# One folding product fewer, the x1 moves taken apart, and new orders on four engines

## The diff under test

`bk` is copied by GpSimd beside Wk's transpose in `w_t`, whose parts now stand in the order Wv, Wq, Wk, bk. One product then gives both Wq Wk^T and Wq's product with bk, and ScalarE scales both into one tile `folded_w`, in which `value_w` follows; the column of the shift is now the first of the values. On SyncE the stores and loads of x1 are separate steps, and the stores of units 1 and 2 both go ahead of the load of unit 1. Seven more warm-up products stand after the second turned image, and the orders of ScalarE, VectorE and TensorE and the PSUM bank of most steps are new.

```diff
-        w_t = sb("w_t", [P, 3, C])
-        score_w = sb("score_w", [P, C + 1])
-        value_w = sb("value_w", [P, C + 1])
+        w_t = sb("w_t", [P, 3 * C + 1])
+        folded_w = sb("folded_w", [P, 2 * C + 2])
+        score_bias = folded_w[:, 0:1]
+        score_w = folded_w[:, 1:C + 1]
+        value_w = folded_w[:, C + 1:2 * C + 2]
...
# SyncE
-            move_x1(0)
-            move_x1(1)
-            move_x1(2)
+            store_x1(0)
+            load_x1(0)
+            store_x1(1)
+            store_x1(2)
+            load_x1(1)
+            load_x1(2)
...
# GpSimd
+            def bk_beside_weights():
+                pool.wait_ge(first_loaded, 16)
+                nc.gpsimd.tensor_copy(w_t[:, 3 * C:3 * C + 1], bk).then_inc(bk_beside, 1)
...
# ScalarE
-                nc.scalar.mul(score_w[:], banks[M_BANK][:, 0:C + 1], SCALE).then_inc(score_w_ready, 1)
+                nc.scalar.mul(folded_w[:, 0:C + 2], banks[M_BANK][:, 0:C + 2], SCALE).then_inc(score_w_ready, 1)
...
             score_weights()
+            normalise(0)
             score_w_first()
-            normalise(0)
             queries(0)
...
# VectorE
-                nc.vector.tensor_scalar_mul(value_w[:, C:C + 1], folded[:, C:C + 1], SCALE)
...
+            outputs(0)
             second_maxima(4)
             second_invert(3)
-            outputs(0)
...
# TensorE
-                nc.tensor.matmul(banks[M_BANK][:, 0:C], wq_t, wk_t, start=True, stop=True)
-                nc.tensor.matmul(banks[M_BANK][:, C:C + 1], wk_t, bq, start=True, stop=True).then_inc(m_multiplied, 1)
+                pe.wait_ge(bk_beside, 1)
+                nc.tensor.matmul(banks[M_BANK][:, 1:C + 2], wq_t, w_t[:, 2 * C:3 * C + 1], start=True, stop=True)
+                nc.tensor.matmul(banks[M_BANK][:, 0:1], wk_t, bq, start=True, stop=True).then_inc(m_multiplied, 1)
...
-                                           (C, 1, wq_t, bk),
...
             turn_x(1)
+            warm_up(7)
+            pe.wait_ge(w_t_ready, 1)
             turn_x(2)
             turn_x(3)
             score_weights()
...
             queries(0)
-            pe.wait_ge(folded_ready, 1)
+            values(0)
             turn_x(6)
             turn_x(7)
-            values(0)
             scores(0)
...
+            attend(6)
+            attend(7)
+            pe.wait_ge(g_ready, 3)
+            second_values(2)
             second_project(3)
-            attend(7)
-            second_values(2)
-            pe.wait_ge(g_ready, 3)
+            second_scores(2)
+            pe.wait_ge(x1_ready, 5)
             turn_beta(0)
-            second_scores(2)
+            pe.wait_ge(hwo_ready, 2)
+            second_project(4)
             pe.wait_ge(g_ready, 4)
             second_values(3)
-            pe.wait_ge(hwo_ready, 2)
-            second_project(4)
```

More of the change, by code:

```diff
@@ L23 @@
 EPS = 1e-3
+M_AT, SHIFT_AT, VALUE_AT = 1, 0, 1
 SCALE = float(C) ** -0.5
@@ L114, in conv_seq @@
         banks = [bank(f"bank{n}") for n in range(8)]
[L115 to L125, removed]
+        X_BANK = (0, 2, 1, 5, 6)
+        QM_BANK = (0, 4, 1, 5, 4)
+        VAL_BANK = (4, 2, 7, 0, 3, 6, 0, 7)
+        SCORES_BANK = (0, 7, 1, 3, 6, 5, 4, 2)
+        ATTN_T_BANK = (None, 1, 2, 5, 5, 5, 3, 5)
+        AV_BANK = (3, 6, 4, 5, 4)
+        FGH_BANK = (3, 2, 3, 5, 2)
+        SECOND_BANK = (3, 2, 3, 5, 6)
+        BETA_BANK = (4, 4, 2, 2, 2)
+        Y_BANK = (7, 4, 3, 5, 2)
+        W_T_BANK, M_BANK, FOLDED_BANK = 1, 3, 4
         WARM_UP_BANK = 7
@@ L138, in conv_seq @@
         w_t_ready = sem("w_t_ready")
+        bk_beside = sem("bk_beside")
         m_multiplied = sem("m_multiplied")
@@ L237, in _, with store_attn @@
         def _(sp):
-            def move_attn(b):
+            def store_attn(b):
                 n = ATTN_BY_DMA.index(b)
@@ L244, in move_attn, with load_attn, store_x1 @@
                                  ).then_inc(attn_stored[n], 16)
+            def load_attn(b):
+                n = ATTN_BY_DMA.index(b)
                 sp.wait_ge(attn_stored[n], 16 * (P // S))
                 sp.dma_start(attn_t[:, b], attn_dram[n].rearrange("p i f -> p (i f)")).then_inc(attn_loaded[n], 16)
-            def move_x1(v):
+            def store_x1(v):
                 n = X1_BY_DMA.index(v)
@@ L254, in move_x1, with load_x1 @@
                                  ).then_inc(x1_stored[n], 16)
+            def load_x1(v):
+                n = X1_BY_DMA.index(v)
                 sp.wait_ge(x1_stored[n], 16 * (P // S))
@@ L267, in _ @@
             sp.dma_start(second_sb[:], second_params).then_inc(second_loaded, 16)
-            move_attn(0)
-            move_x1(0)
-            move_x1(1)
-            move_x1(2)
+            store_attn(0)
+            load_attn(0)
+            store_x1(0)
[4 more added lines that the diff above has]
+            load_x1(2)
             store(0)
@@ L313, in key_rows @@
                 last.then_inc(f_rows_ready, 1)
+            bk_beside_weights()
             reciprocal_deviation(0)
@@ L332, in weights_turned @@
                 act.wait_ge(w_transposed, 1)
-                nc.scalar.copy(w_t[:].rearrange("p n c -> p (n c)"), banks[W_T_BANK][:, 0:3 * C]).then_inc(w_t_ready, 1)
+                nc.scalar.copy(w_t[:, 0:3 * C], banks[W_T_BANK][:, 0:3 * C]).then_inc(w_t_ready, 1)
             def score_weights():
                 act.wait_ge(m_multiplied, 1)
-                nc.scalar.mul(score_w[:], banks[M_BANK][:, 0:C + 1], SCALE).then_inc(score_w_ready, 1)
+                nc.scalar.mul(folded_w[:, 0:C + 2], banks[M_BANK][:, 0:C + 2], SCALE).then_inc(score_w_ready, 1)
             def score_w_first():
                 act.wait_ge(m_multiplied, 1)
-                nc.scalar.mul(score_w_hi[:], banks[M_BANK][:, 0:C], SCALE).then_inc(score_w_hi_ready, 1)
+                nc.scalar.mul(score_w_hi[:], banks[M_BANK][:, M_AT:M_AT + C], SCALE).then_inc(score_w_hi_ready, 1)
             def normalise(b):
@@ L354, in queries @@
                 nc.scalar.activation(flat(qm_hi if SPLIT[u] else qm, unit), banks[QM_BANK[u]][:, 0:len(unit) * TOK],
-                                     ACT.Identity, bias=score_w[:, C:C + 1]).then_inc(qm_ready, 1)
+                                     ACT.Identity, bias=score_bias).then_inc(qm_ready, 1)
             def values(b):
@@ L422, in _ @@
             queries(1)
+            values(2)
             exps(0)
@@ L426, in _ @@
             queries(2)
-            values(2)
+            normalise(7)
+            normalise(6)
             values(3)
             values(4)
+            exps(1)
             queries(3)
-            normalise(6)
-            normalise(7)
-            exps(1)
             values(5)
             exps(2)
+            queries(4)
+            turned_attn(1)
             exps(3)
             values(6)
-            queries(4)
-            turned_attn(1)
+            values(7)
             turned_attn(2)
             exps(4)
-            values(7)
             exps(5)
             turned_attn(3)
+            second_queries(0)
             exps(6)
-            second_queries(0)
             turned_attn(4)
+            exps(7)
             turned_attn(5)
-            exps(7)
             second_exps(0)
             second_values(0)
+            second_queries(1)
             turned_attn(6)
-            second_queries(1)
             turned_attn(7)
@@ L456, in _ @@
             second_queries(2)
+            second_values(1)
             second_queries(3)
-            second_values(1)
             turned_beta(0)
@@ L464, in _ @@
             second_values(2)
+            turned_beta(2)
             second_exps(4)
-            turned_beta(2)
+            turned_beta(3)
             second_values(3)
-            turned_beta(3)
             second_values(4)
@@ L512, in value_weights @@
                 folded = banks[FOLDED_BANK][:]
-                nc.vector.tensor_scalar_mul(value_w[:, C:C + 1], folded[:, C:C + 1], SCALE)
-                nc.vector.tensor_scalar_mul(c0[:], folded[:, C + 1:C + 2], SCALE)
-                nc.vector.tensor_tensor(out_bias[:], folded[:, C + 2:C + 3], bp, ALU.add)
-                nc.vector.tensor_copy(value_w[:, 0:C], folded[:, 0:C]).then_inc(folded_ready, 1)
+                nc.vector.tensor_scalar_mul(c0[:], folded[:, C:C + 1], SCALE)
+                nc.vector.tensor_tensor(out_bias[:], folded[:, C + 1:C + 2], bp, ALU.add)
+                nc.vector.tensor_copy(value_w[:, 1:C + 1], folded[:, 0:C]).then_inc(folded_ready, 1)
             def score_w_rest():
                 dve.wait_ge(score_w_hi_ready, 1)
-                nc.vector.scalar_tensor_tensor(score_w_lo[:], banks[M_BANK][:, 0:C], SCALE, score_w_hi[:],
+                nc.vector.scalar_tensor_tensor(score_w_lo[:], banks[M_BANK][:, M_AT:M_AT + C], SCALE, score_w_hi[:],
                                                ALU.mult, ALU.subtract).then_inc(score_w_lo_ready, 1)
@@ L537, in query_rest @@
                 dve.wait_ge(qm_ready, u + 1)
```

(143 more changed lines are left out.)

3 lines of the change are left out of this document (2 added, 1 removed).

## What the kernel has to compute

```python
xn = (x - mean) * rsqrt(var + 1e-3) * gamma + beta      # per image and channel
q, k, v = xn @ Wq + bq, xn @ Wk + bk, xn @ Wv + bv
attn = softmax((q @ k.T) * C ** -0.5)                    # 256 x 256 per image
x1 = xn + (attn @ v) @ Wp + bp

f, h = maxpool2x2(x1 @ wf), maxpool2x2(x1 @ wh)          # 64 keys per image
g = x1 @ wg
y = gamma1 * (softmax(g @ f.T) @ h) @ wo + x1
```

## Where the time went without the edit

| | |
|---|---|
| median of 3 runs | 49.49 us (48.92 to 50.02) |
| profiled execution | 49.31 us |
| its span | 47.5 us |
| TensorE (PE) busy | 43.4 us, 91% of the span |
| VectorE (DVE) busy | 37.7 us, 79% |
| ScalarE (ACT) busy | 33.5 us, 70% |
| GpSimd (POOL) busy | 10.2 us, 22% |
| chain that ended last | PE 88%, DVE 4%, ACT 1%, issue 1% |
| granted TensorE clock | full in every slice |

### Its profile

How to read it: one execution, slowest core, us unless ns; L and a number is a source line. 1 busy time by engine, 2 the same in 40 slices (tenths; PEclk the granted TensorE clock), 3 DMA queues, 4 the chain that set the end, 5 groups by cost and what they waited for, 6 DMA issues and landing times.

```text
span 47.5 us, 987 instructions
## 1 busy us (share of the span) xinstructions
PE 43.4 (91%) x284; PEld 37.4 (79%) x284; DVE 37.7 (79%) x149; ACT 33.5 (70%) x106; POOL 10.2 (22%) x26
## 2 busy tenths in 40 slices
PE   3999999999999999999999999999999999799400
PEld 3999896996886899898695997797958799799200
DVE  0000899999999999999999999999989959999000
ACT  0900463479999799997983499999279999994500
POOL 3997172803105000000000060004003304000000
PEclk9999999999999999999999999999999999999999
DMA  0589950000000440700000064075400593274872
GB/s 0 56 316 352 289 188 16 0 0 0 14 0 0 117 111 14 207 0 0 0 0 0 0 133 95 11 210 121 107 7 0 99 268 75 52 261 159 284 249 99
DMA packets 7348, 4.64 MB, mean 98 GB/s; under 512 B 3632, under 2 KB 7088, under 8 KB 7344
## 3 DMA queue, kind: packets, MB, share of 16 engines
q1 hardware_dynamic: 7200, 4.33, 33.4%
q10 hardware_dynamic: 144, 0.27, 1.7%
HBM read 2.49 MB, written 2.10 MB: 97 GB/s over the span
## 4 chain that ended last, share of the span: by engine, by line
PE 88%; DVE 4%; ACT 1%; issue 1%
PE bank L824 15%; PE bank L804 11%; PE bank L735 8%; PE bank L834 8%; PE bank L772 8%; PE bank L811 7%; PE bank L870 6%; PE bank L789 6%; PE bank L764 4%; PE bank L850 3%; PE bank L857 2%; PE bank L756 2%; PE bank L843 2%; PE bank L798 1%; PE bank L799 1%; PE bank L800 1%
## 5 line engine op out<-in xcount | busy, mean ns | idle before, releaser
L365 ACT ACTIVATE attn<-bank,exp_bias 128x256 f32<-128x256 f32 x16 | 7.4, 471 | 2.1 <-DVE exp_bias L553 2.0
L824 PE MATMUL bank<-attn_t,val 128*128 128x256 f32 x32 | 8.2, 383 | 0.0
L311 POOL COPY f_rows<-pooled 16x64 f32<-16x64 f32 x10 | 2.8, 282 | 22.0 <-DVE pooled L601 21.8
L479 DVE BATCH_NORM_STATS2 stats<-bank 128x6 f32<-128x256 f32 x8 | 3.3, 423 | 4.8 <-PE bank L764 4.8
L824 PEld LDWEIGHTS bank<-attn_t,val 128*128 128x128 f32 x32 | 5.8, 190 | 1.7 <-ACT attn_t L371 0.7
L804 PE MATMUL bank<-xn,qm 128*128 128x256 f32 x24 | 5.8, 380 | 0.0
L804 PEld LDWEIGHTS bank<-xn,qm 128*128 128x128 f32 x24 | 4.4, 190 | 1.4 <-ACT val L359 0.5
L545 DVE TENSOR_REDUCE neg_max<-bank 128x2 f32<-128x512 f32 x8 | 5.5, 684 | 0.0
L564 DVE TENSOR_SCALAR attn<-attn,exp_rinv 128x256 f32<-128x256 f32 x16 | 4.9, 346 | 0.1
L772 PEld LDWEIGHTS bank<-value_w,xn 128*128 128x128 f32 x32 | 4.4, 192 | 0.3
L371 ACT COPY attn_t<-bank 128x512 f32<-128x512 f32 x7 | 3.9, 586 | 0.9 <-PE bank L811 0.9
(11 more groups left out here) (86 smaller groups left out, 91.9 us busy)
## 6 DMA issues: line engine op xcount, KB each, us to landing
out<-y_sb SPq DMA_DIRECT2D x8, 128.0 KB, 1.8
x_sb<-x SPq DMA_DIRECT2D x3, 256.0 KB, 4.8
x_dram<-x_blocks SPq DMA_DIRECT2D x12, 64.0 KB, 2.1
x_rows<-x_dram SPq DMA_DIRECT2D x3, 256.0 KB, 2.7
first_sb<-first_params ACTq DMA_DIRECT2D x1, 259.0 KB, 3.3
x_sb<-x SPq DMA_DIRECT2D x2, 128.0 KB, 3.1
attn_dram<-attn_blocks SPq DMA_DIRECT2D x4, 64.0 KB, 1.8
attn_t<-attn_dram SPq DMA_DIRECT2D x1, 256.0 KB, 2.5
```

Source lines behind the costliest of these rows:

```text
L365: last = nc.scalar.activation(attn[:, b, t], banks[SCORES_BANK[b]][:, t * TOK:(t + 1) * TOK], ACT.Exp, bias=exp_bias[:, b, t:t + 1], accum ...
L824: last = nc.tensor.matmul(banks[AV_BANK[v]][:, at:at + TOK], val[:, b, k, 0:C], attn_keys(b, k), start=(k == 0), stop=(k == T - 1))
```

## Expected

TensorE was taken to bound the kernel: +0.1 us at the first scores and -0.45 us behind them, near -0.3 us, gave 49.2 us, 8 times in 10 between 48.4 and 50.1.

## Timing with the edit

New time over old: 0.9896, so faster.

The kernel after takes 49.17 us (median of 20 runs, 48.44 to 49.89), the kernel before 49.55 us (20 runs, 48.91 to 50.14). The ratio is 0.9896, with a 95% interval of 0.9852 to 0.9939; in a second series, among the experiments, it was 0.9809 (0.9749 to 0.9870). The ratios stand for a gain of 0.5 and of 0.9 us; the medians of the 20 runs lie 0.38 us apart.

A forecast was written before the change was run, and what follows sets the result against it.

The forecast's parts named there:

- The sum: Whole kernel: +0.1 us at the first scores and -0.45 us behind them, near -0.3 us, giving 49.2 us.
- The work added on TensorE: Ahead of the first scores: seven warm-ups add 0.77 us, one product less saves 0.22 us, so 0.55 us more.
- That it is absorbed: Up to the first scores: most of the 0.55 us vanishes in waits; they end where they did or 0.2 us later.
- The removed product: Among the folding products: the one-column product of Wq's transpose and bk goes, 0.22 us less TensorE work.
- The gaps behind: Behind the first scores: of 0.9 us of gaps (attend 0.26, last projection 0.28, beta some 0.4), half, 0.45 us, returns.
- The earlier last projection: In the tail: projecting the last unit earlier shortens VectorE's queue, where TensorE waited some 0.4 us for beta of unit 2.
- The moves of x1: Stores and loads of x1 apart: they take nothing off the chain.
- The other side: From 9 to 30 us: a reordered VectorE maximum or division makes TensorE wait, the 0.77 us is not absorbed: 50.2 us.

The follow-up runs named there:

- the new tail behind the old order: Kernel before with the new orders of TensorE, VectorE and ScalarE only behind the second scores of unit 1, attend(6) in its old place: ratio 1.0102 to before.

## Review

### Why the prediction was right in its total, and where a term of it was off

The main cause of the outcome is the new orders of TensorE, ScalarE and VectorE behind the first scores. With everything changed but the orders the kernel took 0.9975 of the time before (0.9931 to 1.0019); with the orders and without the folded product it took 0.9841 (0.9783 to 0.9900). In the traces the stretch from the end of the first scores (the first product of queries and tokens, of image 0) to the last product, with the same products in both, went from 34.35 us to 33.91 us; 0.31 of these 0.44 us lie ahead of the projection of unit 2, 0.13 behind its start.

**The sum.** I forecast 49.2 us, about 0.3 less; measured were 49.17 us and a ratio of 0.9896. The last product ended 0.57 us earlier in the profiled execution, and 0.12 of that lay ahead of the turned weights, in the 34 warm-ups that both kernels have. That the total came out within 0.03 us is luck: a second series gave the same kernel 0.9809 of the time before, 0.4 us further down than the first.

**The work added on TensorE** was the term that was mis-sized (the growth of TensorE's own work by seven warm-ups less one product). I priced the seven warm-ups at the 0.11 us of each of the first 34, 0.77 us together; they took 0.41 us, 0.059 each, since TensorE's pace had doubled by then. With the removed product's 0.22 us the work grew by 0.19 us, not by 0.55.

**That it is absorbed** was right. From the turned weights (where TensorE starts to turn them) to the end of the first scores it was 5.35 us before and 5.34 after. The reason that I gave, the earlier normalisation and the values ahead of the last turns, is only part of it. By the two chains the seven added 0.41 us and the two turned images behind them 0.16 (0.60 us where such turns take 0.44). Against this stand the removed product with 0.22, a shorter product for `score_w` with 0.18 (0.22 us for 0.40, as TensorE no longer waits for the copy of the turned weights there), 0.15 in the turns and values behind the first queries, and 0.04 in the queries. `score_w`'s product started 0.44 us later, where I had said 0.65. Without the seven the kernel took 0.9842 of the time before, between the two values that it took with them (0.9896 and 0.9809), and two executions with the same start, one with and one without them, both ended the first scores at 10.61 us: the seven stand in a wait for ScalarE's copy of the turned weights, a term that my sum didn't have.

**The removed product** I had counted as 0.22 us less. With it put back, 0.12 us of it showed up to the end of the first scores (5.46 us against 5.34), and 0.03 on the whole way from the turned weights to the last product (39.28 us against 39.25). So most of it falls into waits; the rest is too small for these runs.

**The gaps behind** came out at the forecast size: I expected 0.45 us back and found 0.44. The gaps of 0.26 us at an attend and 0.28 us at the last projection closed, and VectorE left the chain. That half was the right share is luck, as I had given no reason for it: what the runs show is that closed gaps were partly replaced by new ones, as 0.24 us at the last second values.

**The earlier last projection** was right as a place of gain, and right in that it brings beta of unit 2 earlier, but wrong in the wait that it spares. With that projection alone put behind the next small product the kernel took 1.0102 of the time before, 0.57 us more from first scores to last product than after. Beta of unit 2 came 0.46 us later, but TensorE waited for the pooled keys of units 3 and 4, not for beta.

**The moves of x1** brought nothing that could be seen, as forecast: they are in the kernel with everything but the orders, whose interval leaves up to 0.7% for them and the fold together.

**The other side**, 50.2 us through a reordered step that makes TensorE wait, did not come about. How near it lay the runs show: the new tail behind the old order took 1.0102 of the time before, with one attend (that of image 6) moved as well 1.0070, and the new order with that attend put back 1.0167. In the first of them and in the last the chain shows TensorE's waits between 33 and 38 us, at ScalarE's copies of turned attention and of keys, and not between 9 and 30 us, where I had placed them. One misplaced step cost more than the whole change gains.

**What stays open** is a share for each placing. The gain was shown to belong to the orders together; single placings taken out lost more than the total (0.9809 to 0.9896 went to 1.0167 and 1.0102), so their effects don't add up. The one closed gap of 0.26 us at the attend of image 6 is most of the 0.31 us gained ahead of the projection of unit 2, yet that attend moved alone with the tail gave no gain. Which of the earlier steps on ScalarE and VectorE between 10 and 30 us are needed wasn't tried.

### What to carry to other kernels

Where one engine is nearly always busy, read its order as pairs of a wait and its cover: for each step that waits on a chain over other engines, add up that chain from the trace, and see whether the products in between are as long. Here 2.2 us over VectorE and ScalarE were covered by one projection and two attends of 0.86 us each, and not by one projection and one attend; taking that attend away cost more than the change had gained. Price an added instruction by rows from the place where it will stand, not from where its like stood before, and don't expect an isolated part of a re-laid order to bring its part of the gain.

### What the runs showed of the hardware

The same warm-up product of 128 columns was issued every 0.107 us in the first stretch (34 in 3.64 us) and every 0.059 us in the added seven (0.41 us), while the granted clock of the profile reads 1.00 in both stretches. The first pace is that of the level of 1.2 GHz (128 columns in 0.107 us), the second near that of 2.4 GHz (0.053), so in the first microseconds the granted clock of the profile was no guide to the pace. The Trainium skill, "TensorE: Matmul & The Clock Gate", section "Wait — 56ns, not 53.3ns?", gives 106.7 ns and 55.6 ns from start to start for 128 columns; the trace agrees on the first, with 107, and lies 3 ns over the second, with 59.

The moment at which the pace doubled differed between executions. In that of the kernel after it fell into the first stretch, whose last two products started 0.100 and 0.060 us behind the one ahead of them; in that of the kernel before all the last ones stood 0.107 us apart, and the stretch took 3.77 us for 3.64. This is the 0.12 us by which the kernel after was ahead at the turned weights. The two turns of image 0 took 0.23 us in the kernel after and 0.43 in one that is the same up to the last projection, and the end of the first scores lay at 9.98 us in the one and at 10.61 in the other. So two single profiles can differ by 0.6 us in the start, more than the change; lengths of stretches behind it compare better (33.91, 33.82 and 33.87 us in three kernels with the new order), but not always: the same order of steps, from the end of the first scores to the projection of unit 2, took 24.51 us in the kernel before and 24.85 in that with the new tail alone.
